# Attention with a learned index: the first loads and the order of index queries and index keys are changed

**Profiler page.** How to read it: one execution, slowest core, us unless ns; L and a number is a source line. 1 busy time by engine, 2 the same in 40 slices (tenths; PEclk the granted TensorE clock), 3 DMA queues, 4 the chain that set the end, 5 groups by cost and what they waited for, 6 DMA issues and landing times.

```text
span 206.3 us, 4103 instructions; the slowest of 8 cores (200.2 to 206.3 us)
## 1 busy us (share of the span) xinstructions
PE 181.5 (88%) x1461; PEld 142.3 (69%) x1461; DVE 155.3 (75%) x365; ACT 129.9 (63%) x286; POOL 49.2 (24%) x54
## 2 busy tenths in 40 slices
PE   0277989999999999898958996599999999999984
PEld 0145549998889999662307895597986887888752
DVE  2685456239999999999992661848999999988753
ACT  2136524138885669599855897279895695787610
POOL 8000000000000531998972409404500000000000
PEclk9999999999999999999996999579999999999999
DMA  6995997988992089481490000000000000000001
GB/s 164 211 311 179 309 392 263 308 286 307 296 310 106 4 297 294 137 279 66 132 297 34 0 3 0 2 3 0 0 3 2 3 0 3 2 0 3 5 0 51
DMA packets 6964, 26.11 MB, mean 127 GB/s; under 512 B 1184, under 2 KB 1824, under 8 KB 5792
## 3 DMA queue, kind: packets, MB, share of 16 engines
q1 hardware_dynamic: 6944, 25.84, 38.9%
HBM read 25.58 MB, written 0.26 MB: 125 GB/s over the span
## 4 chain that ended last, share of the span: by engine, by line
PE 74%; ACT 10%; DMA 8%; DVE 2%; POOL 2%; issue 2%; SPq 1%; DVEq 0%; POOLq 0%; ACTq 0%
PE ps L929 64%; PE ps L1167 7%; DMA wearly<-in_wown 5%; DMA spare<-in_vow 4%; POOL Ql L405 2%; ACT Qh L475 2%; ACT treg L475 2%; PE ps L954 1%; DVE Sm L874 1%; PE ps L1187 1%; ACT treg L593 1%; ACT treg L639 1%; ACT ireg L598 1%; ACT Wc L475 1%; DVE pairw L913 0%
## 5 line engine op out<-in xcount | busy, mean ns | idle before, releaser
L475 ACT ACTIVATE treg<-ps 128x384 f16<-128x384 f32 (+4 forms) x56 | 27.0, 502 | 12.8 <-PE ps L1167 11.2
L895 DVE TENSOR_TENSOR treg<-ps,treg 128x384 f16<-128x384 f32 (+3 forms) x48 | 26.0, 552 | 5.5 <-ACT treg L475 5.1
L874 DVE CUSTOM_DVE_ANT_0 Sm<-ps,xreg 128x128 f32<-128x128 f32 (+7 forms) x32 | 24.0, 751 | 6.7 <-ACT xreg L475 4.0
L639 ACT ACTIVATE treg<-Sm,nmax 128x128 f32<-128x128 f32 (+7 forms) x32 | 24.8, 774 | 5.8 <-DVE nmax L874 5.2
L929 PE MATMUL ps<-KTh,Qh 128*128 128x512 f32 (+3 forms) x48 | 20.3, 423 | 3.9 <-DVE nmax L874 3.9
L1167 PE MATMUL ps<-ident,treg 128*128 128x128 f32 x144 | 23.7, 284 | 0.0
L929 PEld LDWEIGHTS ps<-Vhl,treg 128*128 128x128 f16 x432 | 17.5, 100 | 6.2 <-issue 3.6
L846 DVE MAX8 top<-acc 128x8 f32<-128x1024 f32 x16 | 19.6, 1226 | 0.5
L929 PE MATMUL ps<-Vhl,treg 128*128 128x64 f16 x432 | 19.7, 196 | 0.0
L848 DVE MATCH_REPLACE8 acc<-top,acc 128x1024 f32<-128x1024 f32 x16 | 19.3, 1208 | 0.0
L1167 PEld LDWEIGHTS ps<-ident,treg 128*128 128x128 f32 x144 | 16.6, 144 | 2.9 <-issue 1.9
(11 more groups left out here) (172 smaller groups left out, 365.4 us busy)
## 6 DMA issues: line engine op xcount, KB each, us to landing
ireg<-in_iqw SPq DMA_DIRECT2D x4, 1024.0 KB, 18.5
hreg<-in_headw SPq DMA_DIRECT2D x4, 1024.0 KB, 11.0
spare<-in_vow SPq DMA_DIRECT2D x6, 576.0 KB, 12.3
ireg<-in_vow SPq DMA_DIRECT2D x5, 576.0 KB, 14.9
xreg<-in_x SPq DMA_DIRECT2D x4, 512.0 KB, 9.0
pairw<-in_pairw SPq DMA_DIRECT2D x4, 512.0 KB, 11.5
hreg<-in_vow SPq DMA_DIRECT2D x3, 576.0 KB, 7.5
xreg<-in_vow SPq DMA_DIRECT2D x2, 576.0 KB, 6.9
```

Source lines behind the costliest of these rows:

```text
L475: return nc.scalar.activation(out, in_, ACT.Copy)
L639: nc.scalar.activation(Pr[i % 2][:, 0:n], Sm2[i % 2][:, 0:n], ACT.Exp, bias=nmax[:, i:i + 1], scale=-1.0, accum_out=den[:, i:i + 1]).then_ ...
L874: V.tensor_tensor_reduce(Sm2[i % 2][:, 0:n], src, mrep[:, mask_at(b):mask_at(b) + n], -SCALE, 3.0e38, ALU.add, ALU.min, nmax[:, i:i + 1]). ...
L895: V.tensor_tensor(PTl[:, n % NBUF, 0:nb * P], ps[:, BANK["turn", n], 0:nb * P], PTh[:, n % NBUF, 0:nb * P], ALU.subtract).then_inc(s_lo, 1)
```

**Starting point.**

| | us |
|---|---|
| median of 3 runs | 207.59 (206.84 to 208.33) |
| profiled execution, its own time | 208.09 |
| span of its slowest core (core 3) | 206.3 |
| spans of the eight cores | 200.2 to 206.3 |
| TensorE busy, core 3 | 181.5 (88%) |
| VectorE busy | 155.3 (75%) |
| ScalarE busy | 129.9 (63%) |
| mean granted TensorE clock, cores 3 and 5 | 0.975 |
| mean granted TensorE clock, the other six | 0.983 to 0.992 |

**Computes.**

```python
xn = layernorm(x)                                   # 1024 x 512
# index branch: which 128 keys each query may see
iq = (xn @ idx_wq_w).reshape(S, 16, 128)            # 512 x 2048
ik = xn @ idx_wk_w                                  # 512 x 128
iw = xn @ idx_weights_w * 16 ** -0.5
idx = einsum(iw, relu(iq . ik)) * 128 ** -0.5       # causal, 1024 x 1024
mask = top128(idx) & causal
# latent attention, 32 heads
q_lat = rmsnorm(xn @ q_a_w); q = q_lat @ q_b_w      # nope 128 + rope 64 a head
kv = rmsnorm((xn @ kv_a_w)[:, :64]) @ kv_b_w; k_pe = rope(...)
s = softmax(where(mask, (q_nope . k_nope + rope(q_pe) . k_pe) * 192 ** -0.5, -inf)) @ v @ o_w
# gate: base layer plus the top 2 of 8 LoRA experts
g = silu(xn @ W_base.T + b_base + lora(xn))
out = x + s * g
```

**Patch.**

`wown` is loaded ahead of all key rows. The first block of index-query weights (`iqw[0]`, 1,024 KB) and the index-key weights (`ikw`, 256 KB) are loaded ahead of key-row pairs 2 and 3 (512 KB each). On TensorE, index-query block 0 stands between the transposes of tiles 1 to 4 and index keys 0, and index-query block 1 between the transposes of tiles 5 to 8 and index keys 1; both stood behind index keys 1. ScalarE's copies of the two query blocks move in the same way. VectorE's list is unchanged.

```diff
--- before.py
+++ after.py
@@ -308,13 +308,13 @@
             def index_weights(j):
                 sp.dma_start(iqw[:, j], A["iqw"][j]).then_inc(s_iqw[j], 16)
 
+            sp.dma_start(wown, A["wown"]).then_inc(s_wown, 16)
             key_rows(0)
             key_rows(1)
-            sp.dma_start(wown, A["wown"]).then_inc(s_wown, 16)
+            index_weights(0)
+            sp.dma_start(ikw, A["ikw"]).then_inc(s_ikw, 16)
             key_rows(2)
             key_rows(3)
-            sp.dma_start(ikw, A["ikw"]).then_inc(s_ikw, 16)
-            index_weights(0)
             for dst, src in ((wqb[:, :], A["wq_norm"].partition_broadcast(P)), (ropeC[:, :], A["ropeC"]), (ropeS[:, :], A["ropeS"]),
                              (rowpos[:, :], A["rowpos"])):
                 sp.dma_start(dst, src).then_inc(s_const, 16)
@@ -515,16 +515,16 @@
             normed(8, 2)
             act.wait_ge(s_pjc, 1)
             nc.scalar.activation(qn[:, :], pj[:, 0:QR], ACT.Square, accum_out=small[:, 48:49]).then_inc(s_sq, 1)
+            index_queries(0)
             index_keys(0)
             for t in range(5, NT + 1):
                 transposed(t)
             act.wait_ge(s_ms, 1)
             nc.scalar.activation(small[:, 50:51], small[:, 49:50], ACT.Sqrt).then_inc(s_rt, 1)
+            index_queries(1)
             index_keys(1)
             act.wait_ge(s_logit, 1)
             nc.scalar.activation(small[:, 64:72], small[:, 56:64], ACT.Exp).then_inc(s_ex, 1)
-            index_queries(0)
-            index_queries(1)
             index_queries(2)
             index_queries(3)
 
```

**After the run.** The kernel now needs 8.0% more time.

| | before | changed |
|---|---|---|
| median, us (10 runs each) | 207.68 (205.85 to 208.54) | 223.79 (221.33 to 227.11) |
| ratio | 1 | 1.080 (95%: 1.073 to 1.087) |
| profiled execution, us | 208.09 | 223.88 |
| spans of the eight cores, us | 200.2 to 206.3 | 218.4 to 222.1 |
| mean granted TensorE clock | 0.975 to 0.992 | 0.842 to 0.857 |

The account below looks back on a forecast made before the run. TensorE was taken to bound the first 45 us, its earlier start moving everything after it. Earlier transposed copies (0.6 us) plus covered waits (1.6 us) gave 2.2 us: 205.4 us expected, with 203.7 to 207.5.

Parts of the forecast that it names:

- the clock taken as noise: Whole kernel: the clock of the slowest core, 0.975, was named the main noise of the forecast time.
- The strongest way to the other side: Key rows: last rows land at 22 us or later, copies wait, index keys start 3 us late: 209 us.
- The sum: First 45 us: 0.6 + 1.6 = 2.2 us gained, the queries ending near 42.7 instead of 44.9 us.
- The projections starting at 8.4 us: TensorE's start: weights land near 7.5 us, projections start at 8.4, the 3.9 us wait shrinks to about 0.7.
- The first copy of transposed rows at 16.9 instead of 17.46 us: ScalarE, after normalisation ends at 16.4 us and the projections' copy (0.46 us): 0.6 us gained.
- The two waits of 0.78 us ahead of the index keys: TensorE waiting for ScalarE's copies: a query block of 3.6 us covers each wait, 1.6 us gained in both.
- The last key rows near 18 us and the deviation near 20: Late key rows land 3 us later; fourth copy near 21.3, just ahead of the query block's end at 22.1.
- The router's vector chain ending just ahead of the index heads: VectorE's router chain ends about 0.3 us before the first index head needs it.

**Why the prediction was wrong.**

**The main cause.** The 16 us came from TensorE's clock: in the changed kernel the granted clock fell to 0.81 at about 26 us and stayed there until about 187 us, on at least one pair of cores in every execution whose cores are listed, and the slowest core is the metric. In one later execution of the unchanged kernel, cores at a mean of 0.86 took 220.0 to 222.1 us and cores at 0.975 to 0.992 took 201.1 to 206.4. With x and weights set to zero, which leaves every instruction and load in place, no profiled core had 0.81, and the kernels took 207.5 us before and 206.8 us changed, side by side on a chip where the kernel before with real values took 223.6. On real values without the plateau they are level as well: 206.3 and 207.3 us changed, 206.6 and 207.0 us before, on one chip. So the 8% is the plateau, not waiting or extra work. That the change brought the plateau on is not shown (see below).

**The step that failed: the clock taken as noise.** The forecast took the slowest core's clock of 0.975 as the main noise and carried all stages from 26.9 us on over at full speed. The clock was the outcome. The profile before gave no row of 0.81, but it did show what the forecast leaned on without pricing: TensorE busy for 56 to 57 of the 57 us from 27 to 84 us, on all eight cores, at 1.00. The strongest way to the other side was sought in late key rows, with 209 us; no case with another clock level was named, and the range ended at 207.5.

The Trainium skill has such a level: "TensorE: Matmul & The Clock Gate", section "Seeing it yourself", tells of a peak-current limiter that takes a die to 13/16 of the clock, 1.95 GHz, when three cores of it run dense matmuls, and says that zero operands don't trip it. By that rule the level and the dependence on values agree with the runs here (0.81; none on zeros). That it takes the whole die does not: here two of a die's four cores had it beside two without it, and the measurement decides.

**What is not settled.** Why, in the comparison that gave the result, ten runs of the kernel before stayed free of the plateau and none of the changed ones did. Which chip it was, and whether both kernels ran on the same one, was not noted, so a difference of chips is not excluded. In a later set, with both on one chip, it went the other way: the kernel before was at 223 us or more in 10 of 12 runs and free in 2, the changed one free in 2 of 4. On a second chip the new order of query blocks and keys alone, with the loads of before, was free in 2 of 6 runs, beside 7 of the kernel before at 223.0 us or more. Both kernels run on either side, and the side differs between sets of runs, pairs of cores and executions. Counted by pairs of cores (0 and 1, 2 and 3, ...) with a lowered mean clock, the kernel before had 43 of 116 in the later sets, the changed kernel 31 of 48 in the result and 4 of 16 later, the new loads alone 12 of 16 and the new order alone 5 of 24; so it stays open whether the new loads make the plateau likelier. Two theories on the trigger fell. The new order of query blocks is not it by itself, by its two free runs. The idle 2 us behind the early projections, with the half clock that follows, isn't needed: the kernel before fell to 0.81 at 24 to 25 us without any, and so did the change with the projections held back (33 us) and, on a core whose idle time was filled by added matmuls, the change with that filler (23 us). In the profiled executions with all values real the fall came during an index-key block (128x512 matmuls) or within some 2 us of its end, which is an observation and was not tested.

**The sum, away from the plateau.** 2.2 us were forecast; on zeros 0.7 us were measured (207.49 to 206.75, with ranges that overlap), and the first index head began 0.8 us earlier (mean of eight cores, 43.74 to 42.95). On real values without the plateau it began 0.3 us earlier (44.03 to 43.72, one execution each).

- The projections starting at 8.4 us: right, 8.48; the wait of 3.9 us fell to 0.8.
- The first copy of transposed rows at 16.9 instead of 17.46 us: right, 16.75 (core 1). On this core it came by another way, as both early pairs were worked off together from 10.40 us; on cores 0, 4 and 7 the second pair's statistics began at 11.4 to 12.0 us, as forecast.
- The two waits of 0.78 us ahead of the index keys, to be covered by query blocks: right, both are gone, and TensorE runs from 19.20 us to the end of the first key block without one.
- The last key rows near 18 us and the deviation near 20: right on three cores (0, 3 and 4, deviation at 19.9 to 20.2 us), late on the others (20.6 to 21.4). On core 1 the statistics of the last rows began at 18.15, as forecast, but both late pairs were then worked off together, four statistics in 2.54 us where two took 1.29, and the deviation came at 21.21. It cost little, as the query block ran until 23.6.
- What was left out: the 2 us of idle TensorE between projections and transposes follow from the forecast's own numbers (projections from 8.4 us, which last 4.96 us, so until 13.4; normalising of the rows from 14.9) and had no price beyond the waiting. Behind it the granted clock was 0.50 from about 17.5 to 20.9 us (core 1). The query block took 4.54 instead of 3.74 us, and 8 transposes 1.94 instead of 1.12: 0.8 us each, together about the 1.5 us by which the sum was too large. A run bears this out in part: with matmuls added to shorten the idle time, the query block was back at 3.74 us on seven cores, and on the five of them at 1.00 up to that point (0, 1, 2, 3, 7) the first index head began at 42.5 us in the mean, against 43.5 on the same cores of the changed kernel run beside it without the plateau: 1.0 us. The Trainium skill, "TensorE: Matmul & The Clock Gate", section "What's actually happening", has the array's clock gated down to 1.2 GHz after idling; the 0.50 behind the gap agrees. Idle time alone does not decide it, though: the kernel before waited 3.9 us ahead of its projections, was listed at 1.00 and ran them in 4.96 us, against 4.93 here.
- The router's vector chain ending just ahead of the index heads: right as far as the waits tell, as TensorE has none on VectorE there (core 1, up to 110 us).

**What to carry to other kernels.**

When all cores run TensorE densely, look at the granted clock of every core before pricing a schedule: a kernel whose profile shows no 0.81 may stand at the edge of a limit that costs 8%, far more than the 1% a reordering can win. Compare versions only within one clock level, core by core, or run both on zeros to see what the schedule alone is worth; and repeat both versions side by side, on a chip that is noted down and on another, before an 8% step is put down to a change. A start moved forward that opens an idle stretch behind it can be paid for twice, once in waiting and once in half clock.

**What the runs showed of the hardware.**

- A third clock level, 0.81, in pairs of cores, in some executions and not in others. In the five profiled executions with all values real that had it, it ended 157 to 162 us after it began on every such core, whether it began at 23, 26 or 36 us, with TensorE busy on both sides of the end; what sets this length is not known. With the index-query weights at zero it began at 92 us and lasted to the end of the span. VectorE's and ScalarE's durations didn't move with it: the MAX8 (VectorE's search for the eight largest values) took 1,226 ns before and 1,223 in the changed kernel, and ScalarE's 24 Relu instructions on the index scores (128x512) took 582 ns each in both, while the mean of the attention's 128x128 transposes went from 284 to 303 ns.
- The granted-clock column can miss a stretch at half clock. In the changed kernel run again, core 0 is listed at 1.00 from 16 to 22 us:

```profile
15.55 3.95 PE L954 MATMUL ps<-ident,xreg 128*128 128x128 f32 x16 [1.78 <-DVE xreg L728]
19.29 4.93 PE L929 MATMUL ps<-xoT,ireg 128*128 128x128 f32 x32
```

  The 16 transposes, with a short wait among them, take 3.95 us and the query block 4.93, as long as or longer than where 0.50 is listed, against 3.74 for the block at full clock. The durations are the surer sign.
